# Attention and a mixture of experts on one core: second layer of every third unit with the weights stationary, and its rows transposed back

## The chip, the cores and the metric

One core of one Trainium2 chip. The metric is the device time of one execution in microseconds (us). TensorE (PE) multiplies, and its weight loads are listed apart as PEld. VectorE (DVE), ScalarE (ACT) and GpSimd (POOL) compute, POOL also issues the indirect DMAs, and SyncE (SP) issues the plain loads and stores.

## The reference, cut to what matters

```python
x = x + attention(layernorm(x), ctx_768)              # 4 x 1024 tokens of 256, 64 keys per batch
# mixture of experts on xf = layernorm(x), E = 8 experts, H = 1024, top 2 of 8
gates = softmax(xf @ Wg.T); topw, topi = top_k(gates, 2)
C = int(round(2 * T * 1.05 / 8))                      # T = 4096, so C = 1075 slots for each expert
buf = the first C tokens that chose each expert, in order of choice and token
h = gelu(einsum('ecd,edh->ech', buf, W1) + b1)        # 256 -> 1024
y = einsum('ech,ehd->ecd', h, W2) + b2                # 1024 -> 256
out = x + sum over each token's two choices of topw * y
```

## The kernel before

The first part, up to about 115 us, runs the attention and the routing and leaves `x1` in the output and each token's normalised row with its gates in `rows_scratch` in DRAM. The second part is the expert loop. Each expert has 9 tiles of 128 slots (C = 1075, so the last has 51 slots, treated as 52 rows), grouped into three units of three tiles (UT = 3, UE = 3): 24 units. A unit's columns are 384, and 308 in the third unit of an expert. A loop of three turns holds six units (BODY = 6), and the last six units are written out after it.

Every product is made from three matmuls of float32r parts: high x high, low x high and high x low. For each unit:

- `unit_tokens` and `gather` (POOL, L485 to L498) fetch three tiles of rows into a ring of three buffers, `gathered`.
- `turn` (PE, L1275) transposes them into `ps_turn` by six transpositions; `input_high` (ACT, L655) and `input_low` (DVE, L1025) split them into `in_hi` and `in_lo`.
- `up` (PE, L1286) makes one chunk c of 128 hidden columns in one of three PSUM banks by six matmuls whose moving operand is the unit's 384 or 308 columns. `gelu` (ACT, L662), `hidden_high` and `hidden_low` (DVE, L1036, L1041) turn it into `h_hi` and `h_lo`.
- `down` (PE, L1305) makes the second layer. The hidden rows of one tile are stationary (128 x 128, or 128 x 52 for the last tile) and W2's 256 columns move: 3 tiles x 8 chunks x 3 matmuls = 72. They come in eight parts of nine, into one bank of `ps_y` per tile. The first matmul of tile j waits until the tile j of the unit before was added (`y_summed`).
- `add_bias` (DVE, L1046) adds b2 out of PSUM into `y_sum`, `scale` (ACT, L677) multiplies by the gate into `y_out`, and POOL scatters it into the output with an accumulating indirect DMA (L532).

The order on each engine is written out by hand in one `step3(it, u, last)` per engine. In step u, PE does for c = 0..7: `up(u+1, c)`, at c = 4 also `turn(u+2)`, then part c of `down(u)`. ACT does the gelus of u+1, with `scale(u, 0)` behind c = 4, `input_high(u+2)` at c = 5, `scale(u, 1)` behind c = 7 and `scale(u, 2)` at the end. DVE does the high and low parts of u+1, with `add_bias(u, 0)` at c = 3, `add_bias(u, 1)` and then `input_low(u+2)` at c = 6, and `add_bias(u, 2)` at the end. In step u POOL alternates: gather a tile of u+3, scatter a tile of u.

A scatter waits for its scaled tile (`y_ready`) and for every scatter before it to land (`y_added`), L528 and L530. `scale(u, j)` waits until the scatter of tile (u-1, j) has landed (L679), since `y_out` has one buffer per tile. In the written-out last six units, units 3 and 4 run `down` ahead of the next unit's `up`, and ACT runs the three scalings ahead of the gelus. SP loads the next expert's W1 and W2 when the raw buffers are free.

Of the kernel before, what the change touches and what calls it, by code (L numbers as in the profile page):

```python
# [20 lines left out]
P = 128  # L21
# [19 lines left out]
def xattn_moe(nc, x, ctx, Wq, bq, Wk, bk, Wv, bv, Wg, W1, b1, W2, b2, out):  # L41
# [8 lines left out]
    KD = D // P  # L50
# [28 lines left out]
    with ExitStack() as stack:  # L79
# [11 lines left out]
        ps_xT, ps_score, ps_att, ps_place, ps_table = bank[0], (bank[1], bank[6]), bank[3:5], bank[5], bank[7]  # L91
        ps_pT, ps_count, ps_zeros = bank[2][:, 0:P], bank[2][:, P:2 * P], bank[2][:, 2 * P:4 * P]
        ps_up, ps_turn, ps_y = bank[0:3], bank[3:5], bank[5:8]


        ident = sb("ident", [P, P])
# [113 lines left out]
        h_f32 = sb("h_f32", [P, 3, UT * P])  # L210
        h_hi = [sb(f"h_hi{i}", [P, HC, UT * P], F32R) for i in range(2)]
        h_lo = [sb(f"h_lo{i}", [P, HC, UT * P], F32R) for i in range(2)]
        y_sum = sb("y_sum", [P, UT, D])
        y_out = sb("y_out", [P, UT, D])

# [49 lines left out]
        unit_token_made, gate_copied = sem("unit_token_made"), sem("gate_copied")  # L265
        turned, in_hi_made, in_lo_made = sem("turned"), sem("in_hi_made"), sem("in_lo_made")
        up_made, gelu_made, h_hi_made, h_lo_made = sem("up_made"), sem("gelu_made"), sem("h_hi_made"), sem("h_lo_made")
        down_made, y_summed, y_ready, y_added = sem("down_made"), sem("y_summed"), sem("y_ready"), sem("y_added")


# [47 lines left out]

        def unit_cols(u):
            return (UT - 1) * P + tile_rows(u, UT - 1)  # L320

        assert B == 4
        routed = []
# [76 lines left out]
        def _(pool):  # L400
# [115 lines left out]
            def step3(it, u, last):  # L516
                unit = BODY * it + u
                more = not last or u + 3 < BODY
                if more:

                    pool.wait_ge(turned, unit + 1)
                    pool.wait_ge(gate_copied, unit + 1)
                    unit_tokens(it, u + 3)
                for j in range(UT):
                    if more:
                        gather(it, u + 3, j)
                    n_rows, tile = token_rows(u, j), UT * unit + j
                    pool.wait_ge(y_ready, tile + UT + 1)  # L528

                    pool.wait_ge(y_added, 16 * (tile + UT))  # L530
                    pool.sem_inc(pool_waits, 1)
                    pool.indirect_dma_start(  # L532
                        out[:, :], bass.IndirectOffsetOnAxis(ap=unit_token[0:n_rows, u, j:j + 1], axis=0),
                        y_out[0:n_rows, j, :], None, compute_op=ALU.add,
                    ).then_inc(y_added, 16)
# [5 lines left out]
        def _(act):  # L541
# [130 lines left out]
            for c in range(HC):  # L672
                if c == HC // 2:
                    input_high(0, 1)
                gelu(0, 0, c)

            def scale(it, u, j):  # L677
                unit, m = BODY * it + u, tile_rows(u, j)
                act.wait_ge(y_added, 16 * (UT * unit + j + 1))  # L679
                act.wait_ge(y_summed, UT * (unit + 1) + j + 1)  # L680
                act.sem_inc(act_waits, 1)
                act.activation(y_out[0:m, j], y_sum[0:m, j], ACT.Copy, scale=gate_of[0:m, u % 3, j:j + 1]).then_inc(y_ready, 1)  # L682

            def step3(it, u, last):
                unit = BODY * it + u
                e, par = 2 * it + u // UE, (u // UE + 1) % 2
                if last and BODY - 4 < u < BODY - 1:

                    for j in range(UT):
                        scale(it, u, j)  # L690
                    for c in range(HC):
                        gelu(it, u + 1, c)
                        if c == 5 and u + 2 < BODY:
                            input_high(it, u + 2)
                    return
                for c in range(HC):
                    if not last or u + 1 < BODY:
# [23 lines left out]
        def _(dve):  # L721
# [321 lines left out]
                dve.wait_ge(h_hi_made, HC * unit + c + 1)  # L1043
                dve.tensor_tensor(h_lo[u % 2][:, c, 0:N], h_f32[:, chunk % 3, 0:N], h_hi[u % 2][:, c, 0:N].bitcast(F32), ALU.subtract).then_inc(h_lo_made, 1)  # L1044

            def add_bias(it, u, j):  # L1046
                unit, par, m = BODY * it + u, (u // UE) % 2, tile_rows(u, j)
                tile = UT * unit + j
                if u % UE == 0 and j == 0:
                    dve.wait_ge(b2_in[par], 16 * (it + 1))  # L1050
                dve.wait_ge(down_made, tile + 2)
                dve.wait_ge(y_ready, tile + 1)
                dve.tensor_tensor(y_sum[0:m, j], ps_y[j][0:m, 0:D], b2_wide[0:m, par], ALU.add).then_inc(y_summed, 1)  # L1053

            input_low(0, 0)
            for c in range(HC):
# [7 lines left out]
            def step3(it, u, last):  # L1064
# [5 lines left out]
                if last and BODY - 4 < u < BODY - 1:  # L1070

                    for j in range(UT):
                        add_bias(it, u, j)
                for c in range(HC):
                    if more:
                        hidden_high(it, u + 1, c)
# [2 lines left out]
                    if c % 2 == 1 and (not last or u < UE):  # L1079
                        if u % UE == 0:  # L1080
                            w1_low(e + 1, par, c // 2)
                        if u % UE == 1:
                            w2_low(e + 1, par, c // 2)
                    if c == 3 and not (last and BODY - 4 < u < BODY - 1):
                        add_bias(it, u, 0)
                    if c == 6 and not (last and BODY - 4 < u < BODY - 1):
                        add_bias(it, u, 1)
                    if c == 6 and (not last or u + 2 < BODY):
                        input_low(it, u + 2)
                if more:  # L1090
                    hidden_low(it, u + 1, HC - 1)
                if not (last and BODY - 4 < u < BODY - 1):
                    add_bias(it, u, 2)

            steps_of_part3(dve, step3)


        @block.tensor
        def _(pe):
# [175 lines left out]
            def turn(it, u):  # L1275

                unit, ring = BODY * it + u, u % 3
                pe.wait_ge(rows_in[ring], 16 * UT * (2 * it + u // 3 + (ring > 0)))
                pe.wait_ge(in_lo_made, KD * unit)
                for k in range(KD):  # L1280
                    for j in range(UT):
                        m = tile_rows(u, j)
# [22 lines left out]
            def down(it, u, part):  # L1305
# [4 lines left out]
                for q in range(UT * part, UT * (part + 1)):  # L1310
# [11 lines left out]
                    if c == HC - 1:  # L1322
                        ins.then_inc(down_made, 1)

            keep_warm(48)
            for j in range(UT):
                pe.wait_ge(first_in[j], 16)
# [11 lines left out]
            def step3(it, u, last):  # L1339
                if last and BODY - 4 < u < BODY - 1:  # L1340
# [3 lines left out]
                    for c in range(HC):  # L1344
                        up(it, u + 1, c)
                        if c == HC // 2 and u + 2 < BODY:
                            turn(it, u + 2)
                    return
                for c in range(HC):
                    if not last or u + 1 < BODY:  # L1350
# [31 lines left out]
```

## Time and profile before

| | before |
|---|---|
| median of 3 runs | 547.47 us (547.08 to 549.85) |
| the profiled execution, time | 546.62 us |
| its span, first to last instruction | 544.9 us |
| PE busy | 508.1 us, 93% of the span |
| DVE, ACT, POOL busy | 319.9, 250.0, 263.1 us |
| mean granted clock | 0.966 |
| scatters (L532) | 72, 1644 ns of POOL each, 3.9 us to landing |

A row of the timeline gives the start, the duration, the engine, the line, the operation with its tiles, and in brackets the idle time of the engine before it and what ended it. Matmuls are pipelined and their ends are modelled, so the time of one is read from start to start. An indirect DMA's duration is POOL's part of it; its landing comes later.

### The profile page before, as it was taken

The page shows a single profiled execution, that of the slowest core. Times are in us where ns is not written, and L with a number is a line of the kernel's source. Part 1 is how long each engine was busy: PE and PEld are TensorE (multiplying, and loading weights), DVE is VectorE, ACT ScalarE, POOL GpSimd, SP SyncE. Part 2 cuts the span into 40 slices and gives each one's busy share as a digit, 9 for nine tenths or more (in the row PEclk, how much of TensorE's full clock was granted, in tenths as well). Part 3 has the DMA queues.
Part 4 walks back from the last instruction along what each step waited for, and adds up shares of the span by engine and source line. Part 5 has one row for each costly group of instructions (what it writes and reads, how often), then busy time and mean ns, then how long its engine had stood idle before and what let it go on. Part 6 is the DMA issues. An engine that isn't in the chain of part 4 may idle for free. (4 is left out here: it accounts for less than half of the span.)

```text
span 544.9 us, 11270 instructions
## 1 busy us (share of the span) xinstructions
PE 508.1 (93%) x3577; PEld 479.6 (88%) x3577; DVE 319.9 (59%) x910; ACT 250.0 (46%) x597; POOL 263.1 (48%) x309
## 2 busy tenths in 40 slices
PE   6998875899999999999999999999999999999990
PEld 5876653589999999999999999999999999999990
DVE  5578978846565475556656555664665557553340
ACT  2788954234453454344444434543445345433330
POOL 6588654070364535554454544555546445453332
PEclk9999995599999999999999999999999999999996
DMA  7646333144434245223431452244243422322221
GB/s 221 232 135 185 131 128 130 40 120 140 109 80 106 38 118 135 42 51 112 126 61 34 116 126 53 42 127 116 47 118 75 109 38 46 55 40 28 30 24 20
DMA packets 41777, 50.18 MB, mean 92 GB/s; under 512 B 6167, under 2 KB 37495, under 8 KB 41743
## 3 DMA queue, kind: packets, MB, share of 16 engines
q0 software_dynamic: 14944, 18.05, 18.8%
q1 hardware_dynamic: 25439, 31.18, 17.4%
q10 hardware_dynamic: 1360, 0.53, 0.4%
q8 instruction: 17, 0.28, 0.2%
q14 instruction: 17, 0.14, 0.1%
HBM read 32.14 MB, written 17.59 MB: 91 GB/s over the span
## 5 line engine op out<-in xcount | busy, mean ns | idle before, releaser
L532 POOL DMA_INDIRECT out_dram<-y_out,unit_token x72 | 118.4, 1644 | 196.4 <-DMA out_dram<-y_out,unit_token 93.4
L669 ACT ACTIVATE h_f<-bank,b1T 128x384 f32<-128x384 f32 (+1 forms) x192 | 106.9, 559 | 180.8 <-PE bank L1302 178.9
L1039 DVE CAST h_hi<-h_f 128x384 fp32r<-128x384 f32 (+1 forms) x192 | 70.1, 365 | 163.0 <-ACT h_f L669 160.9
L1319 PE MATMUL bank<-w_hi,h_hi 128*128 128x256 f32 (+1 forms) x576 | 164.4, 285 | 0.1
L1321 PE MATMUL bank<-w_hi,h_lo 128*128 128x256 f32 (+1 forms) x576 | 162.3, 282 | 0.0
L1320 PE MATMUL bank<-w_lo,h_hi 128*128 128x256 f32 (+1 forms) x576 | 162.2, 282 | 0.0
L1298 PE MATMUL bank<-in_hi,w_hi 128*128 128x384 f32 (+1 forms) x384 | 125.6, 327 | 0.2
L1302 PE MATMUL bank<-in_lo,w_hi 128*128 128x384 f32 (+1 forms) x384 | 125.3, 326 | 0.0
L1299 PE MATMUL bank<-in_hi,w_lo 128*128 128x384 f32 (+1 forms) x384 | 125.3, 326 | 0.0
L1320 PEld LDWEIGHTS bank<-w_lo,h_hi 128*128 128x128 f32 (+1 forms) x576 | 104.7, 182 | 0.7
L1319 PEld LDWEIGHTS bank<-w_hi,h_hi 128*128 128x128 f32 (+1 forms) x576 | 104.5, 181 | 0.8 <-DVE h_lo L1044 0.3
L1321 PEld LDWEIGHTS bank<-w_hi,h_lo 128*128 128x128 f32 (+1 forms) x576 | 104.9, 182 | 0.0
L1044 DVE TENSOR_TENSOR h_lo<-h_f,h_hi 128x384 fp32r<-128x384 f32 (+1 forms) x192 | 99.8, 524 | 0.0
L495 POOL DMA_INDIRECT gathered<-rows_scratch,unit_token x63 | 67.6, 1073 | 29.6 <-POOL unit_token L487 15.2
L1298 PEld LDWEIGHTS bank<-in_hi,w_hi 128*128 128x128 f32 x384 | 72.4, 189 | 0.8 <-ACT h_f L669 0.4
L1302 PEld LDWEIGHTS bank<-in_lo,w_hi 128*128 128x128 f32 x384 | 72.1, 188 | 0.2 <-DVE in_lo L1030 0.2
L1299 PEld LDWEIGHTS bank<-in_hi,w_lo 128*128 128x128 f32 x384 | 72.3, 188 | 0.0
L682 ACT ACTIVATE y_out<-y_sum,gate_of 128x256 f32<-128x256 f32 (+1 forms) x72 | 36.5, 507 | 52.9 <-DVE y_sum L1053 44.9
L1053 DVE TENSOR_TENSOR y_sum<-bank,b_wide 128x256 f32<-128x256 f32 (+1 forms) x72 | 30.0, 417 | 18.1 <-PE bank L1321 18.1
L1213 PE MATMUL bank<-v_sb,pT 128*128 128x264 f32 x64 | 19.6, 431 | 10.1 <-issue 6.7
L1030 DVE TENSOR_TENSOR in_lo<-bank,in_hi 128x384 fp32r<-128x384 f32 (+1 forms) x48 | 23.0, 521 | 5.2 <-ACT in_hi L660 5.2
L660 ACT CAST in_hi<-bank 128x384 fp32r<-128x384 f32 (+1 forms) x48 | 19.6, 465 | 10.5 <-PE bank L1329 10.5
(162 smaller groups left out, 546.5 us busy)
## 6 DMA issues: line engine op xcount, KB each, us to landing
w_raw<-in_L_ffn_W_dram SPq DMA_DIRECT2D x16, 1024.0 KB, 5.3
rows_scratch<-rows SPq DMA_DIRECT2D x8, 528.0 KB
out_dram<-x SPq DMA_DIRECT2D x16, 256.0 KB
x_sb<-in_x_dram SPq DMA_DIRECT2D x15, 256.0 KB, 3.6
out_dram<-y_out,unit_token POOLq DMA_INDIRECT x72, 3.9
b_wide<-in_L_ffn_b_dram SPq DMA_DIRECT2D x8, 128.0 KB, 3.2
gathered<-rows_scratch,unit_token POOLq DMA_INDIRECT x63, 2.9
wq_sb<-in_L_xattn_Wq_dram ACTq DMA_DIRECT2D x1, 256.0 KB, 3.6
```

The lines of the kernel that those rows point to most:

```text
L495: pool.indirect_dma_start(gathered[0:n_rows, ring, j, :], None, rows_dram[:, :], bass.IndirectOffsetOnAxis(ap=unit_token[0:n_rows, index, ...
L532: pool.indirect_dma_start(out[:, :], bass.IndirectOffsetOnAxis(ap=unit_token[0:n_rows, u, j:j + 1], axis=0), y_out[0:n_rows, j, :], None, ...
L669: act.activation(h_f32[:, chunk % 3, 0:N], ps_up[chunk % 3][:, 0:N], ACT.Gelu, bias=cols(b1T, HC * e + c, 1)).then_inc(gelu_made, 1)
L682: act.activation(y_out[0:m, j], y_sum[0:m, j], ACT.Copy, scale=gate_of[0:m, u % 3, j:j + 1]).then_inc(y_ready, 1)
L1039: dve.tensor_copy(h_hi[u % 2][:, c, 0:N], h_f32[:, chunk % 3, 0:N]).then_inc(h_hi_made, 1)
L1044: dve.tensor_tensor(h_lo[u % 2][:, c, 0:N], h_f32[:, chunk % 3, 0:N], h_hi[u % 2][:, c, 0:N].bitcast(F32), ALU.subtract).then_inc(h_lo_mad ...
L1298: pe.matmul(to, w1_hi[par][:, k, cut], hi, start=(k == 0), stop=False)
L1299: pe.matmul(to, w1_lo[par][:, k, cut], hi, start=False, stop=False)
L1302: ins = pe.matmul(to, w1_hi[par][:, k, cut], lo, start=False, stop=(k == KD - 1))
L1319: pe.matmul(to, hi, w2_hi[par][:, c, :], start=(c == 0), stop=False)
L1320: pe.matmul(to, hi, w2_lo[par][:, c, :], start=False, stop=False)
L1321: ins = pe.matmul(to, lo, w2_hi[par][:, c, :], start=False, stop=(c == HC - 1))
```

## The change

For the third unit of each expert but the last expert's (units 2, 5, ..., 20), the second layer is made the other way round. `down_across` keeps W2 stationary (128 x 128 pieces) and moves the unit's 308 hidden columns: 2 halves of the output x 8 chunks x 3 matmuls = 48, in parts of six behind `up(u+1, 0)` to `up(u+1, 5)` and the last twelve behind `up(u+1, 6)`. The result is transposed in two banks of `ps_y`. `copy_across` (ACT) copies each half into a new buffer `yT`; behind `up(u+1, 7)`, `turn_back` (PE) transposes it back by six transpositions into `ps_back`, which is the third bank of `ps_y` and the two of `ps_turn`. The three bias adds and the three scalings of such a unit now stand at the end of DVE's and ACT's step. On POOL all three gathers of unit u+3 stand ahead of the three scatters of unit u in that step. The other units are as before, but for one wait of `turn` in third units.

```diff
+        ps_back = (ps_y[2], ps_turn[1], ps_turn[0])
+        yT = sb("yT", [P, KD, UT * P])
+        def is_across(u, last):
+            return u % UE == UE - 1 and not (last and u == BODY - 1)
...  POOL, step3
+                if is_across(u, last):
+                    for j in range(UT):
+                        gather(it, u + 3, j)
                 for j in range(UT):
-                    if more:
+                    if more and not is_across(u, last):
                         gather(it, u + 3, j)
...  ACT
+            def copy_across(it, u, half):
+                e, N = 2 * it + u // UE, unit_cols(u)
+                act.wait_ge(yT_made, KD * e + half + 1)
+                act.copy(yT[:, half, 0:N], ps_y[half][:, 0:N]).then_inc(yT_copied, 1)
...  ACT, step3
+                if is_across(u, last):
+                    for c in range(HC):
+                        gelu(it, u + 1, c)
+                        if c == 4:
+                            copy_across(it, u, 0)
+                        if c == 5:
+                            input_high(it, u + 2)
+                        if c == 6:
+                            copy_across(it, u, 1)
+                    for j in range(UT):
+                        scale(it, u, j)
+                    return
...  DVE, step3
+                late = is_across(u, last) or (last and BODY - 4 < u < BODY - 1)
-                    if c == 3 and not (last and BODY - 4 < u < BODY - 1):
+                    if c == 3 and not late:
                         add_bias(it, u, 0)
-                    if c == 6 and not (last and BODY - 4 < u < BODY - 1):
+                    if c == 6 and not late:
                         add_bias(it, u, 1)
...
                 if more:
                     hidden_low(it, u + 1, HC - 1)
-                if not (last and BODY - 4 < u < BODY - 1):
+                if not late:
                     add_bias(it, u, 2)
+                if is_across(u, last):
+                    for j in range(UT):
+                        add_bias(it, u, j, True)
...  PE, turn
+                if u % UE == UE - 1:
+                    pe.wait_ge(y_summed, UT * (unit - 1))
...  PE
+            def down_across(it, u, part):
+                unit, N, e, par = BODY * it + u, unit_cols(u), 2 * it + u // UE, (u // UE) % 2
+                for q in range(KD * part, KD * (part + 1) if part < HC - 2 else KD * HC):
+                    half, c = q // HC, q % HC
+                    to, cut = ps_y[half][:, 0:N], slice(half * P, (half + 1) * P)
+                    if c == 0:
+                        pe.wait_ge(y_summed, UT * unit + half + 1)
+                    if half == 0:
+                        pe.wait_ge(h_lo_made, HC * unit + c + 1)
+                    hi, lo = (h[u % 2][:, c, 0:N] for h in (h_hi, h_lo))
+                    pe.matmul(to, w2_hi[par][:, c, cut], hi, start=(c == 0), stop=False)
+                    pe.matmul(to, w2_lo[par][:, c, cut], hi, start=False, stop=False)
+                    ins = pe.matmul(to, w2_hi[par][:, c, cut], lo, start=False, stop=(c == HC - 1))
+                    if c == HC - 1:
+                        ins.then_inc(yT_made, 1)
+            def turn_back(it, u):
+                unit, e = BODY * it + u, 2 * it + u // UE
+                pe.wait_ge(yT_copied, KD * (e + 1))
+                pe.wait_ge(y_summed, UT * (unit + 1))
+                pe.wait_ge(in_lo_made, KD * (unit + 3))
+                for j in range(UT):
+                    m = tile_rows(u, j)
+                    for half in range(KD):
+                        ins = pe.transpose(ps_back[j][0:m, half * P:(half + 1) * P], yT[:, half, j * P:j * P + m], ident[:])
+                    ins.then_inc(down_made, 1)
...  PE, step3
+                if is_across(u, last):
+                    for c in range(HC):
+                        up(it, u + 1, c)
+                        if c == HC // 2:
+                            turn(it, u + 2)
+                        if c < HC - 1:
+                            down_across(it, u, c)
+                    turn_back(it, u)
+                    return
```

## Rows read from the trace of the kernel before

**Rows 1.** Windows of busy time: columns PE, PEld, DVE, ACT, POOL, clock, DMA.

```profile
core 0: us, PE busy (x) PEld busy (x) DVE busy (x) ACT busy (x) POOL busy (x), PEclk, DMA share, GB/s
238.00:290.00 52.00, 52.00 (x381) 51.37 (x380) 29.99 (x76) 23.25 (x47) 25.98 (x21) 1.00 0.36 86
```

**Rows 2.** Timeline of PE: starts of the first matmul of groups, steps 7, 8.

```profile
245.84 0.28 PE L1319 MATMUL bank<-w_hi,h_hi 128*128 128x256 f32 x1
...
246.92 0.30 PE L1298 MATMUL bank<-in_hi,w_hi 128*128 128x308 f32 x1
...
247.76 0.28 PE L1319 MATMUL bank<-w_hi,h_hi 128*128 128x256 f32 x1
...
279.53 0.28 PE L1319 MATMUL bank<-w_hi,h_hi 128*52 128x256 f32 x1
...
280.58 0.33 PE L1298 MATMUL bank<-in_hi,w_hi 128*128 128x384 f32 x1
```

**Rows 3.** Timeline of PE: six transpositions of a `turn`, second matmul behind it.

```profile
255.48 0.82 PE L1283 MATMUL bank<-ident,gathered 128*128 128x128 f32 x6
...
256.26 0.28 PE L1320 MATMUL bank<-w_lo,h_hi 128*128 128x256 f32 x1
```

**Rows 4.** Timeline of ACT, DVE and PE: from unit 8's step to the next.

```profile
279.92 0.58 ACT L669 ACTIVATE h_f<-bank,b1T 128x384 f32<-128x384 f32 x1 [1.53 <-PE bank L1302]
...
280.81 1.02 DVE L1044 TENSOR_TENSOR h_lo<-h_f,h_hi 128x384 fp32r<-128x384 f32 x2
...
281.65 0.28 PE L1319 MATMUL bank<-w_hi,h_hi 128*128 128x256 f32 x1
...
281.74 0.41 DVE L1053 TENSOR_TENSOR y_sum<-bank,b_wide 52x256 f32<-52x256 f32 x1
...
282.29 0.51 ACT L682 ACTIVATE y_out<-y_sum,gate_of 52x256 f32<-52x256 f32 x1 [1.39 <-DVE y_sum L1053]
```

**Rows 5.** Timeline of ACT and POOL: scatters of units 8 and 9, last gather.

```profile
280.39 0.50 ACT L682 ACTIVATE y_out<-y_sum,gate_of 128x256 f32<-128x256 f32 x1
...
281.81 1.59 POOL L532 DMA_INDIRECT out_dram<-y_out,unit_token  x1 [2.92 <-ACT y_out L682]
...
287.18 2.11 POOL L532 DMA_INDIRECT out_dram<-y_out,unit_token  x1 [2.52 <-DMA out_dram<-y_out,unit_token]
...
293.34 1.61 POOL L532 DMA_INDIRECT out_dram<-y_out,unit_token  x1 [1.94 <-DMA out_dram<-y_out,unit_token]
...
300.33 1.59 POOL L532 DMA_INDIRECT out_dram<-y_out,unit_token  x1 [3.71 <-ACT y_out L682]
302.23 1.00 POOL L495 DMA_INDIRECT gathered<-rows_scratch,unit_token  x1 [0.30 <-issue]
```

**Rows 6.** Timeline of POOL: a pair of scatters; landings of gathers; unit 12's turn.

```profile
208.66 1.60 POOL L532 DMA_INDIRECT out_dram<-y_out,unit_token  x1 [1.13 <-DMA out_dram<-y_out,unit_token]
...
213.02 1.59 POOL L532 DMA_INDIRECT out_dram<-y_out,unit_token  x1 [1.46 <-DMA out_dram<-y_out,unit_token]
...
DMA to landing us min/median/max: 2.5/2.9/4.2
...
307.21 0.82 PE L1283 MATMUL bank<-ident,gathered 128*128 128x128 f32 x6
```

**Rows 7.** Timeline of POOL: scatters at the end; seven more between the last two.

```profile
488.98 1.59 POOL L532 DMA_INDIRECT out_dram<-y_out,unit_token  x1 [3.74 <-ACT y_out L682]
...
493.73 1.78 POOL L532 DMA_INDIRECT out_dram<-y_out,unit_token  x1 [1.90 <-DMA out_dram<-y_out,unit_token]
499.51 1.61 POOL L532 DMA_INDIRECT out_dram<-y_out,unit_token  x1 [4.00 <-ACT y_out L682]
...
537.80 1.76 POOL L532 DMA_INDIRECT out_dram<-y_out,unit_token  x1 [2.99 <-issue]
```

**Rows 8.** Timeline of ACT and PE at the end; windows, columns as in rows 1.

```profile
498.83 0.51 ACT L682 ACTIVATE y_out<-y_sum,gate_of 128x256 f32<-128x256 f32 x1 [3.94 <-DMA out_dram<-y_out,unit_token]
...
530.67 0.28 PE L1321 MATMUL bank<-w_hi,h_lo 128*52 128x256 f32 x1
...
535.00:536.00 1.00, 0.00 (x0) 0.00 (x0) 0.00 (x0) 0.00 (x0) 0.00 (x0) 0.63 0.69 78
```

More of the change, by code:

```diff
@@ L267, in xattn_moe @@
         up_made, gelu_made, h_hi_made, h_lo_made = sem("up_made"), sem("gelu_made"), sem("h_hi_made"), sem("h_lo_made")
+        yT_made, yT_copied = sem("yT_made"), sem("yT_copied")
         down_made, y_summed, y_ready, y_added = sem("down_made"), sem("y_summed"), sem("y_ready"), sem("y_added")
@@ L1044, in hidden_low, with add_bias @@
                 dve.tensor_tensor(h_lo[u % 2][:, c, 0:N], h_f32[:, chunk % 3, 0:N], h_hi[u % 2][:, c, 0:N].bitcast(F32), ALU.subtract).then_inc(h_lo_made, 1)
-            def add_bias(it, u, j):
+            def add_bias(it, u, j, across=False):
                 unit, par, m = BODY * it + u, (u // UE) % 2, tile_rows(u, j)
@@ L1052, in add_bias @@
                 dve.wait_ge(y_ready, tile + 1)
-                dve.tensor_tensor(y_sum[0:m, j], ps_y[j][0:m, 0:D], b2_wide[0:m, par], ALU.add).then_inc(y_summed, 1)
+                dve.tensor_tensor(y_sum[0:m, j], (ps_back if across else ps_y)[j][0:m, 0:D], b2_wide[0:m, par], ALU.add).then_inc(y_summed, 1)
             input_low(0, 0)
```

## The prediction

> **What bounds the kernel now.** I read the windows of busy time first. In one stretch of 52 us inside the expert loop PE is busy for all 52.00 us at clock 1.00, while DVE, ACT and POOL are busy for 30, 23 and 26 [rows 1]. So in the loop the tensor engine's queue sets the pace, and one expert (three units) lasts (488.98 - 281.81) / 4 = 51.79 us, taken from one scatter and its like four experts later [rows 5, 7].
>
> I then read POOL's timeline at the end, because PE stops at 530.67 and the span ends at 544.9 [rows 8]. Each scatter waits until the one before it has landed. From the scatter of unit 20's second tile at 488.98 to the last one at 537.80 they follow one another with nothing else between them: eight of them take 537.80 - 499.51 = 38.29, or 4.79 each [rows 7]. So PE bounds the loop, and from 488.98 on a chain of scatters bounds the end. A change helps in the first place only through PE, and in the second only through the time at which unit 20's scatters start. I call an affected unit U (U = 2, 5, 8, 11, 14, 17, 20) and use U = 8, whose step runs up to 281 us, as the pattern.
>
> **PE's work.** Matmul durations in the rows overlap, so I use start to start. Nine matmuls of 256 columns take 246.92 - 245.84 = 1.08, nine with the 52-row tile 280.58 - 279.53 = 1.05, and six of 308 columns 247.76 - 246.92 = 0.84, so 0.14 each [rows 2]. Unit U's second layer costs 48 x 0.120 + 24 x 0.117 = 8.56 before and 48 x 0.140 = 6.72 after: 1.84 saved. The six transpositions back are priced by six transpositions forward, 256.26 - 255.48 less one matmul of 0.12 = 0.66 [rows 3]. Net on PE: -1.18 per unit, if nothing waits.
>
> The Trainium skill ("TensorE: Matmul & The Clock Gate", section "Back-to-back issue gap") puts the warm gap at columns / 2.4 + 2.5 ns, an estimate of 109 and 131 ns here, so that 1.58 would be saved, not 1.84; the forecast would be some 1.6 us later by it, and the measured starts are what I use.
>
> **What is late after that: the bias adds.** The next unit's second layer may not overwrite the first output bank until unit U's tile 0 has had its bias added. Before, that add stood at c = 3. Now DVE does all three adds after the last hidden_low, and it can't be earlier, because DVE runs in order. Let A be the start of what follows the last group of first-layer matmuls on PE, 279.53 before [rows 2]. The seven groups of second-layer matmuls ahead of A (48 of 0.120 and 15 of 0.117) took 7.51 and now take 6.72, so A is 278.74. From A the rows give: gelu of the last chunk at +0.39 (279.92), the first of two low parts 0.89 later (280.81, behind the chunk's rounding), the add behind them 0.93 later, its end 0.41 later: A + 2.62 = 281.36 [rows 2, 4]. A wake-up as between the add and the scaling, 282.29 - (281.74 + 0.41) = 0.14, makes 281.50 for PE's first matmul of unit 9's second layer, against 281.65 before [rows 4]. Without this wait PE would be there at A + 0.66 + 1.07 = 280.47. So of the 1.18 some 1.03 is lost in a wait, and 0.15 per unit is left. The waits ahead of turning back (ACT's copy of the second half, the next input's low part) end inside this same 1.03 and cost nothing of their own; the copies and the scalings on ACT lie in its idle time [rows 1]. If the transpositions cost 0.4 more, the same wait covers it too.
>
> **POOL.** Unit U's first scaling moves from mid-step to the end: it starts at 281.36 + 0.14 = 281.50, ends 0.50 later, and POOL starts a scatter 281.81 - (280.39 + 0.50) = 0.92 after that [rows 5]: 282.92 for (8,0), where before even (8,1) had started by 281.81. With 4.79 each, (8,1) is at 287.71 and (8,2) at 292.50, against 287.18 before, 5.3 later [rows 5, 7]. The 51-row scatter holds up its successor for 5.78 (493.73 to 499.51), so (9,0) starts at 298.28, against 293.34. The gathers of unit 11, which stand ahead of unit 8's scatters now, are safe. But those of unit 12 are queued one by one between unit 9's scatters, as before. The last of them follows (9,1) by 302.23 - 300.33 = 1.90 [rows 5]. Between two scatters with a gather between them the rows show 4.36 (208.66 to 213.02), 5.37 (281.81 to 287.18) and 6.16 (287.18 to 293.34) [rows 5, 6]; I take 5.2, near the middle one, which is a pair of full tiles ended by the landing. So the last gather is at 298.28 + 5.2 + 1.90 = 305.38, and lands 2.9 later (2.5 to 4.2 [rows 6]): 308.28. PE turns unit 12's rows at 307.21 [rows 6], now 307.06. It waits 1.2, and 0.1 to wake: 1.3. From both ends: 4.36 and 2.5 give 307.04, no wait; 6.16 and 4.2 give 310.54, 3.5. The next unit's last gather has a whole step in which to catch up, since PE is then 1.3 later, and I price it at nothing, up to 1 if a weight load delays it.
>
> On the landing of the gather: the Trainium skill ("DMA: Bandwidth & Descriptors", section "Anatomy of one DMA — SWDGE (gpsimd) path") fits 2.0 us plus the bytes at 436 GB/s, an estimate of 2.3 for one tile; the wait would be 0.7 instead of 1.3 by it and the sum 3.6 us less. The row's 2.9 decides.
>
> Six units (2 to 17) have such a successor; unit 20 has none. Per expert: -0.15 + 1.3 = +1.15, six times +6.9.
>
> **The end.** Four experts after (8,2), (20,2) would start at 292.50 + 207.17 = 499.67, against 493.73: +5.9 [rows 7]. What follows is the same chain of nine scatters, so the end moves by the same 5.9. PE waits there too: the scaling of (21,2) waits for (20,2) to land (498.83, after 3.94 of waiting [rows 8]), ACT's gelus are queued behind it, and PE needs them for its banks. PE idles about 6 us and its clock may fall: after the last matmul at 530.67 it was granted 0.63 between 535 and 536, so for part of that it was at the lower of its two levels, 1.2 GHz [rows 8]. The chain covers most of that, since PE's last matmul is 7 us ahead of the last scatter's start; I allow 0 to 2.
>
> **The sum.** The profiled execution took 546.62 (its span is 544.9); 546.62 + 6.9 + 5.9 = 559.4. The median of the runs is 547.47, 0.85 above it, so I predict 560.
>
> **The rivals.**
> (a) No wait at the turn: the gathers of unit U+4 land in time (the near ends 4.36 and 2.5). Then 546.62 - 6 x 0.15 + 5.9 = 551.6, in the median 552.5. For it: half a microsecond on the pitch and as much on the landing are enough. Against: the nearest rows give 5.4 and 2.9.
> (b) The gathers meet the weight loads and the wait is near its far end, 3.5: 546.62 + 6 x 3.35 + 5.9 + 2 = 574.6; in the median some 572 to 575.
> (c) Not slower: the scatters close up. This hangs on their pace alone: a pace of 4.2, a little under the 4.36 of the shortest pair [rows 6], instead of 4.79 would win back 0.6 on each of two scatters per unit and on each of nine at the end, so that the gathers come in time and the end's 5.9 is nearly gone: 546.62 - 0.9 + 0.3, in the median about 547. It decides from 4.25 down. Against it: eight scatters at the end, with no gather among them, kept 4.79 [rows 7].
> (d) The moving form doesn't run as priced, say at the 0.178 per matmul of 384 columns ((281.65 - 280.58) / 6 [rows 2, 4]) and not at 0.140: up to 48 x 0.038 = 1.8 per unit lost, about 11 to 13 more in all. The 308-column rows are the same form and size, so I give it little.
>
> **Chances.** Forecast with a wait of 0.3 to 2.3 at the turn: 0.52, its range 553 to 567. (a) 0.26. (b) with what lies between 2.3 and 3.5: 0.12. (d) 0.02. (c) and anything else that isn't slower: 0.08, two thirds of it within 0.5% (2.7 us, about what a measurement of this kernel can tell from no change). Range 551 to 571: it takes in (a) and the part of (b) up to a wait of 3. Faster 0.03, within 0.5% 0.05, slower 0.92.
>
> **What would show it.** Right: second-layer groups of 0.14 per matmul in unit U's step; PE idle by about 1 us ahead of the next unit's first second-layer matmul, released by DVE's bias add; idle by about 1.3 us ahead of unit U+4's transpositions, released by a gather; (20,2) near 507 (499.67 and six times 1.15), and from there the same chain to the end. Wrong: no idle time of PE at the turn (a), scatters closer than 4.3 (c), or an expert that lasts 50.6 us instead of 53.

## The result, and the profile after

| | before | changed |
|---|---|---|
| median | 547.54 us (547.08 to 549.85) | 569.3 us (567.89 to 571.16) |
| ratio, 95% interval | | 1.0392 (1.0354 to 1.043) |
| the profiled execution, its span | 546.62, 544.9 us | 570.09, 568.0 us |
| PE busy | 93% | 90% |
| mean granted clock | 0.966 | 0.949 |

The change costs 21.8 us. The direction and the two places of the loss were forecast; the size was 9 us short (560 forecast, range 551 to 571).

The first view is PE's timeline of the changed kernel: the first matmul of the second layer in the unit behind each affected one (units 3, 6, 9, 12, 15, 18, 21), in brackets PE's wait and what ended it.

```profile
179.29 0.38 PE L1352 MATMUL bank<-w_hi,h_hi 128*128 128x256 f32 x1 [0.71 <-DVE y_sum L1080]
...
232.41 0.38 PE L1352 MATMUL bank<-w_hi,h_hi 128*128 128x256 f32 x1 [0.64 <-DVE y_sum L1080]
...
285.74 0.39 PE L1352 MATMUL bank<-w_hi,h_hi 128*128 128x256 f32 x1 [0.61 <-DVE y_sum L1080]
...
338.62 0.38 PE L1352 MATMUL bank<-w_hi,h_hi 128*128 128x256 f32 x1 [0.75 <-DVE y_sum L1080]
...
397.22 0.38 PE L1352 MATMUL bank<-w_hi,h_hi 128*128 128x256 f32 x1 [0.59 <-DVE y_sum L1080]
...
450.40 0.36 PE L1352 MATMUL bank<-w_hi,h_hi 128*128 128x256 f32 x1 [0.88 <-DVE y_sum L1080]
...
506.00 0.35 PE L1352 MATMUL bank<-w_hi,h_hi 128*128 128x256 f32 x1 [1.90 <-DVE y_sum L1080]
```

PE waits for the late bias add each time, as worked out. From unit 3 to unit 18 the experts last 53.12, 53.33, 52.88, 58.60 and 53.18 us, against 51.79 before (and 51.79 + 1.15 = 52.94 forecast): four nearly as forecast, and one 5.5 longer. The sixth, up to unit 21, lasts 55.60 and has longer waits at both places. The same view at the turn of units 6, 9, 12, 15, 18 and 21:

```profile
206.22 0.87 PE L1316 MATMUL bank<-ident,gathered 128*128 128x128 f32 x6 [1.10 <-DMA gathered<-rows_scratch,unit_token]
...
259.56 0.65 PE L1316 MATMUL bank<-ident,gathered 128*128 128x128 f32 x4 [1.19 <-DMA gathered<-rows_scratch,unit_token]
...
312.43 0.76 PE L1316 MATMUL bank<-ident,gathered 128*128 128x128 f32 x5 [0.87 <-DMA gathered<-rows_scratch,unit_token]
...
369.05 1.32 PE L1316 MATMUL bank<-ident,gathered 128*128 128x128 f32 x5 [4.46 <-DMA gathered<-rows_scratch,unit_token]
...
424.10 0.87 PE L1316 MATMUL bank<-ident,gathered 128*128 128x128 f32 x6 [1.04 <-DMA gathered<-rows_scratch,unit_token]
...
478.19 0.87 PE L1316 MATMUL bank<-ident,gathered 128*128 128x128 f32 x6 [1.84 <-DMA gathered<-rows_scratch,unit_token]
```

Before, unit 12's turn waited for nothing [rows 6]. POOL's timeline of units 8 and 9 in the changed kernel shows why it waits now (L542 scatters, L502 gathers):

```profile
287.25 1.63 POOL L542 DMA_INDIRECT out_dram<-y_out,unit_token  x1 [5.67 <-ACT y_out L697]
291.92 1.68 POOL L542 DMA_INDIRECT out_dram<-y_out,unit_token  x1 [3.04 <-DMA out_dram<-y_out,unit_token]
296.65 1.78 POOL L542 DMA_INDIRECT out_dram<-y_out,unit_token  x1 [3.05 <-DMA out_dram<-y_out,unit_token]
...
302.39 1.60 POOL L542 DMA_INDIRECT out_dram<-y_out,unit_token  x1 [1.54 <-DMA out_dram<-y_out,unit_token]
304.30 1.21 POOL L502 DMA_INDIRECT gathered<-rows_scratch,unit_token  x1 [0.30 <-issue]
307.01 1.72 POOL L542 DMA_INDIRECT out_dram<-y_out,unit_token  x1 [1.50 <-DMA out_dram<-y_out,unit_token]
309.04 1.07 POOL L502 DMA_INDIRECT gathered<-rows_scratch,unit_token  x1 [0.31 <-issue]
```

The scatter of unit 8's first tile, (8,0), waits for ACT's late scaling, and from there each scatter waits for the one before: 4.67, 4.73, 5.74, 4.62 us apart (forecast 4.79, 4.79, 5.78, 5.2). The gather at 309.04 is unit 12's last, and PE turns at 312.43, 3.4 later (forecast 2.9 and 0.1 to wake). These answer to [rows 5]. The chain from the gelu of chunk 7 to the add, from ACT's and DVE's timelines with the group of twelve matmuls ahead of it on PE, answers to [rows 2, 4]:

```profile
280.29 0.30 PE L1369 MATMUL bank<-h_hi,w_hi 128*128 128x308 f32 x1
...
282.01 0.34 PE L1331 MATMUL bank<-in_hi,w_hi 128*128 128x384 f32 x1
...
283.44 0.58 ACT L679 ACTIVATE h_f<-bank,b1T 128x384 f32<-128x384 f32 x1 [0.82 <-PE bank L1335]
...
284.33 1.02 DVE L1071 TENSOR_TENSOR h_lo<-h_f,h_hi 128x384 fp32r<-128x384 f32 x2
...
285.27 1.07 DVE L1080 TENSOR_TENSOR y_sum<-bank,b_wide 128x256 f32<-128x256 f32 x3
```

The steps of the chain are 0.89 and 0.94 us, forecast 0.89 and 0.93. The twelve matmuls take (282.01 - 280.29) / 12 = 0.143 each, not 0.140.

The long expert is unit 11's. POOL's timeline, SP's (W1's load) and the windows around the wait (columns as in [rows 1]):

```profile
356.49 1.61 POOL L542 DMA_INDIRECT out_dram<-y_out,unit_token  x1 [1.48 <-DMA out_dram<-y_out,unit_token]
...
364.04 1.66 POOL L542 DMA_INDIRECT out_dram<-y_out,unit_token  x1 [4.63 <-DMA out_dram<-y_out,unit_token]
366.00 1.02 POOL L502 DMA_INDIRECT gathered<-rows_scratch,unit_token  x1 [0.30 <-ACT y_out L697]
...
357.49 0.37 SPq L355 DMA_DIRECT2D w_raw<-in_L_ffn_W_dram  x1
...
364.00:366.00 2.00, 0.59 (x5) 0.33 (x3) 1.81 (x5) 0.99 (x2) 1.66 (x1) 1.00 0.00 0
366.00:369.00 3.00, 0.00 (x0) 0.00 (x0) 0.00 (x0) 0.00 (x0) 1.21 (x2) 0.61 0.57 89
369.00:373.00 4.00, 3.95 (x18) 3.96 (x19) 0.00 (x0) 0.00 (x0) 2.62 (x3) 0.50 0.30 33
373.00:375.00 2.00, 2.00 (x16) 2.00 (x15) 0.46 (x2) 1.01 (x3) 1.53 (x1) 0.89 0.24 68
```

Here W1's load was issued at 357.49, 1 us behind the start of a scatter, (12,0), and the next scatter came 7.55 behind it instead of 4.6. PE stood still for 4.46, its granted clock fell to 0.50 (the lower level, 1.2 GHz), and it went on at that level from 369.05 to some 373.5, which costs about half of these 4.5 us again. So against the others, with their waits of about 1.1, this expert lost 3.4 us by the longer wait and some 2.2 by the clock.

At the end (POOL's timeline; (20,0), (20,2) and the last scatter):

```profile
507.24 1.63 POOL L542 DMA_INDIRECT out_dram<-y_out,unit_token  x1 [7.02 <-ACT y_out L697]
...
516.62 1.78 POOL L542 DMA_INDIRECT out_dram<-y_out,unit_token  x1 [3.11 <-ACT y_out L697]
...
560.95 1.77 POOL L542 DMA_INDIRECT out_dram<-y_out,unit_token  x1 [3.11 <-DMA out_dram<-y_out,unit_token]
```

From (20,2) to the last scatter it is 44.33, against 44.07 before [rows 7]: the chain at the end is the same, only later. (20,2) itself starts at 516.62, forecast "near 507", and 22.9 later than before. Of these 22.9 us 1.4 don't come from the change: in this execution unit 2's turn, ahead of the first affected unit, stands at 135.92 and not at 134.51. Between all the executions shown here this turn differs by up to 2.8 us (134.38 to 137.14), though they have the first part in common.

### The profile page after: what moved, and what is told of

It is laid out like the page before. It is cut to its first block and busy times, and to the rows that moved or that the text cites. A ratio compares the mean times of both kernels' runs of the same rounds, so it can differ in the third digit from the quotient of the medians.

```text
span 568.0 us, 11061 instructions
## 1 busy us (share of the span) xinstructions
PE 511.7 (90%) x3449; PEld 478.5 (84%) x3451; DVE 321.0 (57%) x910; ACT 255.2 (45%) x611; POOL 264.7 (47%) x309
## 5 line engine op out<-in xcount | busy, mean ns | idle before, releaser
L542 POOL DMA_INDIRECT out_dram<-y_out,unit_token x72 | 120.4, 1672 | 215.7 <-DMA out_dram<-y_out,unit_token 115.5
L1352 PE MATMUL bank<-w_hi,h_hi 128*128 128x256 f32 (+1 forms) x408 | 118.7, 291 | 6.3 <-DVE y_sum L1080 6.1
L1353 PE MATMUL bank<-w_lo,h_hi 128*128 128x256 f32 (+1 forms) x408 | 116.6, 286 | 0.0
L1354 PE MATMUL bank<-w_hi,h_lo 128*128 128x256 f32 (+1 forms) x408 | 116.5, 286 | 0.0
L1352 PEld LDWEIGHTS bank<-w_hi,h_hi 128*128 128x128 f32 (+1 forms) x408 | 77.9, 191 | 9.1 <-issue 3.3
L502 POOL DMA_INDIRECT gathered<-rows_scratch,unit_token x63 | 66.3, 1052 | 30.3 <-POOL unit_token L494 16.7
L1354 PEld LDWEIGHTS bank<-w_hi,h_lo 128*128 128x128 f32 (+1 forms) x408 | 78.3, 192 | 0.0
L1353 PEld LDWEIGHTS bank<-w_lo,h_hi 128*128 128x128 f32 (+1 forms) x408 | 78.1, 192 | 0.0
L1369 PE MATMUL bank<-h_hi,w_hi 128*128 128x308 f32 x112 | 34.7, 309 | 0.0
L1371 PE MATMUL bank<-h_lo,w_hi 128*128 128x308 f32 x112 | 34.1, 304 | 0.0
L1370 PE MATMUL bank<-h_hi,w_lo 128*128 128x308 f32 x112 | 34.0, 303 | 0.0
```

Of the source, the lines that this page charges most:

```text
L502: pool.indirect_dma_start(gathered[0:n_rows, ring, j, :], None, rows_dram[:, :], bass.IndirectOffsetOnAxis(ap=unit_token[0:n_rows, index, ...
L542: pool.indirect_dma_start(out[:, :], bass.IndirectOffsetOnAxis(ap=unit_token[0:n_rows, u, j:j + 1], axis=0), y_out[0:n_rows, j, :], None, ...
L1352: pe.matmul(to, hi, w2_hi[par][:, c, :], start=(c == 0), stop=False)
L1353: pe.matmul(to, hi, w2_lo[par][:, c, :], start=False, stop=False)
L1354: ins = pe.matmul(to, lo, w2_hi[par][:, c, :], start=False, stop=(c == HC - 1))
```

## The experiments

**The gathers.** All three gathers ahead of the scatters in every step:

```diff
-                if is_across(u, last):
+                if more:
                     for j in range(UT):
                         gather(it, u + 3, j)
                 for j in range(UT):
-                    if more and not is_across(u, last):
-                        gather(it, u + 3, j)
```

> The changed kernel with all three gathers ahead of the three scatters in every step, not only in third units' steps. Theory G (the loop is lost at the turn of unit U+4, whose last gather is queued between scatters that run late): no wait of PE at any turn, no fall of the clock there, an expert lasts 51.79 - 0.15 = 51.6 us, and the time is 569.3 less some 16 to 17, so 551 to 554. Theory B (the loss comes from the late bias adds and from clock that falls after them, and the turn's wait only absorbs it): the wait moves elsewhere and the time stays over 563.

Measured: 556.68 us, ratio 1.0162 (1.0115 to 1.0209). No turn waits any more. PE's timeline at the second layers behind units 2 and 17:

```profile
178.48 0.39 PE L1350 MATMUL bank<-w_hi,h_hi 128*128 128x256 f32 x1 [0.71 <-DVE y_sum L1078]
...
438.74 0.35 PE L1350 MATMUL bank<-w_hi,h_hi 128*128 128x256 f32 x1 [1.11 <-DVE y_sum L1078]
```

That is 260.26 / 5 = 52.05 per expert. The same two matmuls in the kernel before:

```profile
177.88 0.28 PE L1319 MATMUL bank<-w_hi,h_hi 128*128 128x256 f32 x1
...
437.08 0.28 PE L1319 MATMUL bank<-w_hi,h_hi 128*128 128x256 f32 x1
```

Read at these rows an expert lasts 259.20 / 5 = 51.84 there, so 0.21 is still lost. Theory G holds for the loop. The time came back by 12.6, not 16 to 17: an expert lasts 52.05 and not the 51.6 that was expected, and the chain behind (20,2) takes 45.74 (501.58 to 547.32) and not 44.33.

**Unit 20 as before:**

```diff
-            return u % UE == UE - 1 and not (last and u == BODY - 1)
+            return u % UE == UE - 1 and not (last and u >= UE - 1)
```

> The changed kernel with unit 20, the last that is changed, run as before the change; units 2 to 17 stay changed. Theory C (the end is a chain of scatters that starts with unit 20's): its scatters start some 6 us earlier against PE's position, the chain ends as much earlier, and the time is 569.3 - 6 to 8, so 561 to 563. Rival (the end is set by PE, which waits for ACT and loses clock in the last six units): the chain has slack, and less than 3 us come back, so over 566.

Measured: 560.81 us, 1.0256 (1.0223 to 1.0289): 8.5 less than the changed kernel. POOL's timeline has (20,2) here:

```profile
508.12 1.77 POOL L542 DMA_INDIRECT out_dram<-y_out,unit_token  x1 [1.94 <-DMA out_dram<-y_out,unit_token]
```

That is 8.5 ahead of 516.62. 1.4 of it stands in this execution from the first part on (unit 2's turn is at 134.47, not 135.92), so unit 20 itself gives 7.1 there; the chain behind takes 42.82 (508.12 to 550.94), 1.5 less than 44.33. The end moves with this scatter, and theory C holds.

**Only the order of the change**, in the kernel before: late adds and scalings, gathers ahead; the second layer is made as before.

```diff
+        def is_late(u, last):
+            return u % UE == UE - 1 and not (last and u == BODY - 1)
...
+                if is_late(u, last):
+                    for j in range(UT - 1):
+                        add_bias(it, u, j)
...
+                if is_late(u, last):
+                    for j in range(UT - 1):
+                        scale(it, u, j)
                 scale(it, u, 2)
...
```

> The kernel before, with only the order of the change: in third units but the last the bias adds and scalings stand at the end of the step and the three gathers ahead of the three scatters; the second layer is made as before. Theory G with B's wait: the scatters bunch as in the changed kernel, PE waits at unit U+4's turn in the same way and at the late add by about 0.65 us, and nothing is saved, so 570 to 577. Rival (it is the other way of making the second layer that costs, its matmuls, copies and transpositions back): 547 to 551.

Measured: 579.01 us, 1.0575 (1.0541 to 1.0609), 2 above the range. From the list of PE's waits (us in total, times, longest):

```profile
PE bank L1295 <- DMA gathered<-rows_scratch,unit_token: 14.9, 6, 5.2
```

These are the same six waits, two of them over 4 us. So the loss comes from when unit U's results are finished, not from how they are made: the other way of multiplying by itself gives back 9.7 us of it (579.01 - 569.3), 7 units x 1.18 would be 8.3. That a second long wait, with its clock, stands in this run and not in the other may be the rest.

**W1's load.** First it was moved behind the wait for W2's buffers:

```diff
-                    load_w1(e + 1)
                     sp.wait_ge(w2_hi_made, 4 * e + 4)
                     sp.wait_ge(w2_lo_made, 4 * e + 4)
+                    load_w1(e + 1)
                     load_w2(e + 1)
```

> The changed kernel with the next expert's W1 loaded together with its W2, some 16 us later. In the profile of the change one expert lost 6.8 us instead of 1.3: its scatter (12,0) was in flight when W1's load began at 357.49 and the next scatter started 7.55 later instead of 4.6. Theory L (the extra loss comes from this meeting with W1's load): the long waits go, each expert lasts about 53.2, and the time is 559 to 563. Rival (the length of a scatter varies by itself, or W2's longer load does the same to the gathers of unit U+5): 566 to 573.

Measured: 571.53 us, 1.044 (1.0388 to 1.0491), not told apart from the changed kernel. In PE's waits:

```profile
PE bank L1316 <- DMA gathered<-rows_scratch,unit_token: 13.7, 12, 1.7
```

Both were half right. The wait of 4.46 is gone, and the successor of (12,0) comes after 4.80 us (360.84 to 365.64). But now both loads are issued together, beside the gathers of the next unit (for instance at 214.84 and 215.32, with a gather at 216.81), and there are twelve waits instead of six. So the load was cut to an eighth where it stood, which leaves out the rest of W1 for every expert but the first:

```diff
-                    load_w1(e + 1)
+                    sp.dma_start(w1_raw[:, :, 0:P], one(w1_view, e + 1)[:, :, 0:P]).then_inc(w1_in, 16)
```

> The changed kernel with only an eighth of each next expert's W1 loaded in the expert loop (128 of 1024 columns); the rest of W1 stays that of the first expert, so that part of the computation is left out and the timing of all engines kept. Theory L (W1's load makes single scatters and the gather behind them late): the waits over 4 us at the turn go, no clock falls in the loop, every expert lasts 53.1, and the time is 569.3 - 6 to 9, so 560 to 563. Rival (a scatter of that expert is long whatever else is in flight): the wait of over 4 us at unit 15's turn stays, 567 to 571.

Measured: 562.64 us, 1.0265 (1.0241 to 1.0289).

```profile
PE bank L1316 <- DMA gathered<-rows_scratch,unit_token: 8.3, 6, 2.3
```

6.7 us come back, the longest wait is 2.3, and the successor of (12,0) comes after 5.43 (354.26 to 359.69) instead of 7.55. Theory L holds for the wait of 4.46; what made two of the six still 2.3 was not tried.

**The first add early:**

```diff
                 for c in range(HC):
+                    if c == HC - 1 and is_across(u, last):
+                        add_bias(it, u, 0, True)
                     if more:
                         hidden_high(it, u + 1, c)
...
-                    for j in range(UT):
+                    for j in range(1, UT):
                         add_bias(it, u, j, True)
...  turn_back
-                pe.wait_ge(in_lo_made, KD * (unit + 3))
                 for j in range(UT):
+                    if j == 1:
+                        pe.wait_ge(in_lo_made, KD * (unit + 3))
```

> The changed kernel with the bias add of an affected unit's tile 0 ahead of the rounding of chunk 7 on DVE, and its turning back not waiting for the next input's low part (only tiles 1 and 2 do). Theory B0 (PE waits at the next unit's second layer because tile 0's add stands behind two low parts): that wait, 0.6 to 0.75 us six times, goes, and a scatter starts some 1.5 us earlier against the end of the step, so the turn's waits shrink by half a microsecond too; 569.3 - 6 x 1.5 - 1.5 = 559, range 556 to 563. Rival (the turn of unit U+4 takes up what PE gains, since the gathers are what is late): 565 to 569.

Measured: 556.54 us, 1.0148 (1.0118 to 1.0177), 12.8 less. No wait at the add is left in the loop. The waits at the turn stay: one of 4.35 at unit 15's and five of 0.65 to 1.50, 9.0 in all against 10.5, so they shrank by less than the half microsecond each that was expected. PE does have something to gain, and the rival falls.

**Gathers first and unit 20 as before**, then **with the early add too**:

> The changed kernel with all gathers ahead of the scatters in every step, and unit 20 as before the change. If the two losses add up (G: 569.3 - 556.7 = 12.6, C: 569.3 - 560.8 = 8.5), 548 to 549. If they overlap (the late gathers also delay unit 20's scatters, so that one of them hides part of the other), 551 to 554. In the loop an expert should last 52.0 as in the first of the two, since the wait at the late bias add is left.

> All three together: gathers first in every step, unit 20 as before the change, and tile 0's bias add early. If the saving on PE was only covered by the three waits, an expert lasts 51.8 - 1.1 = 50.7 us and six of them bring 6 to 7 us over the kernel before: 540 to 543. Rival (the chain of scatters, 9 per expert at 4.6 to 5.8 each, is by then as long as the expert, 50.7): 545 to 548, with PE waiting at other places.

Measured: 553.67 us, 1.0103 (1.0077 to 1.0129), and 548.02 us, 1.0005 (0.9988 to 1.0022). The losses don't add up: apart the two edits gave back 12.6 and 8.5, together 15.6. The second run only equals the kernel before, near its rival (545 to 548), although PE waits for nothing in its loop. POOL's timeline of that run, and PE's wait near its end:

```profile
463.93 1.66 POOL L540 DMA_INDIRECT out_dram<-y_out,unit_token  x1 [2.98 <-issue]
...
466.64 1.36 POOL L502 DMA_INDIRECT gathered<-rows_scratch,unit_token  x1 [0.84 <-POOL unit_token L494]
468.30 0.98 POOL L502 DMA_INDIRECT gathered<-rows_scratch,unit_token  x1 [0.30 <-issue]
469.58 0.98 POOL L502 DMA_INDIRECT gathered<-rows_scratch,unit_token  x1 [0.30 <-issue]
470.87 1.61 POOL L540 DMA_INDIRECT out_dram<-y_out,unit_token  x1 [0.30 <-issue]
...
503.77 0.69 PE L1331 MATMUL bank<-in_hi,w_hi 128*128 128x384 f32 x1 [8.28 <-ACT h_f L677]
```

With three gathers between two scatters POOL itself is the limit: 6.94 from one scatter to the next, not 4.6. From 384 to 487 no scatter waits for ACT any more, each waits for the one before or for POOL's own work, while in the kernel before several in each expert wait for ACT. So the chain is full well ahead of the end. (20,2) starts at 497.65 (493.73 before; 1.6 of the difference stands at unit 2's turn, 136.11 against 134.51), and what PE has won is taken back in one wait of 8.28 for ACT, whose scaling waits for that scatter. Theory C was too narrow: the chain of scatters binds the end from wherever it stops being interrupted, not from unit 20 on.

**The kernel before with its gathers first:**

> The kernel before with all three gathers ahead of the three scatters in every step and nothing else. PE waited for no gather in it, so theory G gives no change: 546 to 548.5. If the order of the gathers by itself shortens the scatters or the last chain, under 545, and a part of what the gathers-first runs win is not the turn's wait.

Measured: 547.69 us, 1.001 (0.999 to 1.003). No change, so the order of the gathers by itself wins nothing.

**Two gathers behind the first scatter**, on the changed kernel alone, and with unit 20 as before and the early add:

```diff
-                    if more and not is_across(u, last):
+                    if more and not is_across(u, last) and j < 2:
                         gather(it, u + 3, j)
+                        if j == 1:
+                            gather(it, u + 3, 2)
```

> The changed kernel with one edit on POOL: where gathers and scatters alternate, the second and the third gather both stand behind the first scatter, in the time in which its landing is awaited. In the run with all gathers ahead, three gathers stood between two scatters and those starts were 6.5 to 6.9 us apart instead of 4.6 to 5.8. Theory G2 (the turn waits for a gather that stands behind two scatters; gathers in the landing time cost the chain nothing): the turn's waits go, no long waits where W1's load meets a scatter, an expert lasts 52.0, and the end is as late as predicted for the late unit 20: 569.3 - 6 x (54.4 - 52.0) = 554 to 556. Rival (the last gather is still late, or the scatters get longer by two gathers): 560 or more.

> The changed kernel with that same order of gathers, unit 20 as before the change, and tile 0's bias add early. In the run of the three edits with gathers first, PE's expert lasted 50.87 us and waited for nothing in the loop, but the scatters (20,0) to (20,2) started 4 us later than in the kernel before, and the end with them. Theory C2 (the three gathers between scatters made the chain of scatters so long that it took back what PE won): now the chain is free again before unit 20, and the time is 547.4 - 6 x 0.92 = 541 to 543. Rival (the chain of nine scatters per expert is as long as PE's expert whatever the order of the gathers): 546 to 549.

Measured: 556.29 us, 1.0162 (1.0117 to 1.0208), and **541.89 us, 0.99 (0.9873 to 0.9927)**, 1% less than the kernel before and clear of its noise. In the first, one turn still waits for a gather, by 1.0. The scatter beside W1's load is as long there as in the changed kernel (354.10 to 361.68, 7.58), but no gather of unit 15 waits for it to land, and unit 15's turn doesn't wait. The second's PE waits for neither adds nor gathers in the loop. Two lines of its timeline of PE, the turns of units 2 and 20, and the same two of the kernel before:

```profile
137.04 1.13 PE L1320 MATMUL bank<-ident,gathered 128*128 128x128 f32 x6
...
441.93 1.13 PE L1320 MATMUL bank<-ident,gathered 128*128 128x128 f32 x6
```

```profile
134.51 1.13 PE L1283 MATMUL bank<-ident,gathered 128*128 128x128 f32 x6
...
445.59 1.13 PE L1283 MATMUL bank<-ident,gathered 128*128 128x128 f32 x6
```

An expert lasts 304.89 / 6 = 50.82, against 311.08 / 6 = 51.85 before: 1.03 of the 1.18 us arrive. Six of them are 6.2; 5.6 are measured (547.47 - 541.89). Theory C2 holds.

**52 rows instead of 51** in the last tile's scatter, on top of that:

```diff
-            return C - (ST - 1) * P if u % UE == UE - 1 and j == UT - 1 else P
+            return LAST if u % UE == UE - 1 and j == UT - 1 else P
```

> The run of the three edits (gathers two behind the first scatter, unit 20 as before, tile 0's add early) with 52 rows instead of 51 in the scatter of an expert's last tile; the row more goes to the spare rows behind the output. In all runs the scatter behind the one of 51 rows started 5.7 to 5.8 us after it instead of 4.6. Theory R (51 rows are spread over fewer DMA engines than 52 or 128): that distance falls to 4.6 to 4.9, the last chain of scatters has one such distance, so 541.9 - 1 = 541. Rival (a short scatter is long for another reason, such as its place ahead of the next expert's): the distance stays 5.7 and the time 541.9.

Measured: **538.52 us, 0.9847 (0.9822 to 0.9872)**, 3.4 below the run before it. POOL's timeline, (20,2), its successor and the last scatter:

```profile
487.55 1.45 POOL L544 DMA_INDIRECT out_dram<-y_out,unit_token  x1 [3.14 <-DMA out_dram<-y_out,unit_token]
491.52 1.58 POOL L544 DMA_INDIRECT out_dram<-y_out,unit_token  x1 [2.52 <-DMA out_dram<-y_out,unit_token]
...
529.79 1.44 POOL L544 DMA_INDIRECT out_dram<-y_out,unit_token  x1 [3.04 <-DMA out_dram<-y_out,unit_token]
```

The distance is 3.97 instead of 5.75, so the rival falls; theory R's distance was even too long. The expectation overlooked that the very last scatter is one of 51 rows too. From its start to the end of the span it is 6.1 us now (529.79 to 535.9) and 7.1 in the run before it (532.98 to 540.1). The chain from (20,2) to it is only 0.7 shorter (42.24 against 42.96) and not 1.8, since (23,0) now waits for its own scaling, 6.33 behind its forerunner. So the two profiled executions show 1.7 us of gain behind (20,2). Another 2.6 lie between them from unit 2's turn on (134.46 against 137.04), ahead of the first scatter that was changed, and don't come from the edit. Whether the whole 3.4 between the medians does is not shown.

## Why the prediction was right, and where it was short

The direction, both places of the loss and what PE waits for there were worked out before, and the runs show them. That the range holds the time is in part luck: 569.3 lies above the 553 to 567 that the forecast gave for itself, in the stretch that was kept for rival (b), though the waits at the turn average 1.75 and not 2.3 to 3.5.

- *PE's work.* Right in kind. The moving form costs 0.143, not 0.140, so 1.70 is saved per unit instead of 1.84; with 0.66 for the transpositions back 1.03 of the 1.18 should be left, and 1.03 arrives where nothing waits. The Trainium skill ("TensorE: Matmul & The Clock Gate", section "Back-to-back issue gap") gives a formula for a matmul by itself from which 131 ns were estimated for 308 columns; the measured 143 is farther from that than from 140.
- *The bias adds.* Right in kind: the add comes 1.83 after the gelu's start (0.89 + 0.94, forecast 1.82), and PE's idle time is 0.6 to 0.9 in the loop, forecast about 1. What the late add costs is more than that idle time: 52.05 in the run without waits at the turn, less 50.82 in the one that has the early add too, is 1.23 per expert, forecast 1.03. So the forecast's gain of 0.15 per expert is a loss of 0.21.
- *The wait at the turn* was the mis-sized term. It was sized 1.3 for each of six; measured are 0.87 to 1.84 in five and 4.46 in one, 10.5 in all, and the clock falls behind two of them. Its whole price is 569.3 - 556.3 = 13.0 (the run with two gathers behind the first scatter), against 7.8: 2.7 more by the waits themselves, and the other 2.5 are near what the clock costs behind them (an estimate from the 2.2 behind the long one). The step held the weight loads to be a matter of the far end for all six (rival b, 3.5); in fact W1's load holds up one scatter in one expert by 3 us. And the clock was priced at the end only, not at the turn.
- *The end.* It was sized 5.9 in the sum, and up to 2 for the clock beside it; it is 8.5 by the medians of the run that takes unit 20 out, 7.1 by the start of (20,2) in it. The chain behind (20,2) is as worked out, to 0.3.
- *The rivals.* (a) falls: each of the six turns waited. (b) came true for one expert in six. (c) falls: the scatters kept 4.6 to 4.8. (d) only by 0.003 per matmul.

Together 5.2 (turn), 2.6 (end) and, for the loop's 0.15 gained against 0.21 lost, 2.2 are 10.0 us, against 9.3 missed. The prices overlap, as the run with two of the edits shows, so this sum is a tally and doesn't prove the split.

## What to carry to other kernels

Where two engines' chains are nearly of one length (PE's expert of 51.8 us, nine scatters of 4.6 to 5.8 with the gathers between them), a saving on the one is worth only as much as the other has slack, and each result that is finished later must be followed through every queue behind it, up to the transfers that stand there for a later unit. Put the prefetch into the time in which the queue waits anyway, but no more of it than fits there: two gathers in a landing were free, three were not. Price a wait of about two us or more on TensorE with the clock that may fall behind it.

## What the runs showed of the hardware

- A scatter of 51 rows held up its successor for 5.75 us, one of 128 rows for 4.6 and one of 52 for 3.97 (3.96 to 4.20 in all experts of that run). The Trainium skill ("DMA: Bandwidth & Descriptors", section "Why a DMA increments its semaphore by 16 and not by 1") says that the number of DMA engines is the largest up to 16 that divides the sizes of both sides' slowest dimensions, from which 3 engines for 51 rows, 13 for 52 and 16 for 128 are an estimate, or 17, 4 and 8 rows for each. The three distances have that order; no run here shows the engines themselves.
- Behind a wait of 4.46 us the windows show TensorE at 0.50 from 369 to 373, at work again throughout, and at 1.00 from 373.5. Behind one of 1.84 (unit 21's turn, at 478.19) they show 0.82 from 478 to 480 and 0.50 from 480 to 482, when it was already at work again. The length of the wait alone does not tell: in the run with an eighth of W1 the clock fell to 0.50 behind a wait of 2.30 (at 472.38) and stayed at 1.00 behind one of 2.33 (at 364.79), and in the run with unit 20 as before it stayed at 1.00 behind one of 2.99 (at 423.63).
- Whom a load of 1 MB strikes goes with the moment of its issue in these runs. In the changed kernel W1's load, issued 1.00 us behind a scatter's start, made its successor 3 us later (7.55); issued 1.6 to 2.0 behind one, as in four other experts, it left it at 4.6 to 4.8. W2's load, issued 0.2 to 1.0 us ahead of a scatter's start, went with a successor that came 6.05 to 6.73 behind that scatter, in five experts. Cut to an eighth, W1's load left 5.43 of the 7.55, and the wait that followed from it fell from 4.46 to 2.33.
